# Two mixtures of 32 experts in two halves of the tokens, an attention in steps of two key tiles, and ScalarE loops over single heads

## The edit

In a1 a step holds two key tiles, so four score chunks, two turns of maxima and the products with v of both tiles; the products now stand ahead of the step's last score chunk, as they did in a2, and 12 instead of 8 turns of maxima run ahead of the first head's steps. ScalarE's loop has one head in its body instead of two, in both attentions. In m3 and m4 the tokens are sorted in two halves of 1,024 with slots of their own: 64 tiles for each half, 128 in all, or 32 groups. The inversion and the gathers are gone: GpSimd scatters the rows of the first half to their slots in DRAM in the dispatch phase (32 indirect DMAs) and those of the second in the phase of the experts (32 more), and plain DMAs bring the groups in. When the groups of the first half are stored, GpSimd gathers the 32 rows of that half into buffers that are held, still in the phase of the experts; the phase behind it gathers the other 32. The slots in DRAM are filled with zeros once, by 16 DMAs of GpSimd, early in a1's score phase. The routing of m3 and m4 computes its counts by half.

```diff
@@ -85,8 +86,9 @@
         self.U = units
         self.G = NC4 // units
         self.W = P // self.G
-        self.STEPS = units * NT
-        self.CH = self.STEPS * self.G
+        self.B = units
+        self.STEPS = units * NT // self.B
+        self.CH = self.STEPS * self.B * self.G
         self.MPS = 32 // self.STEPS
 
         self.terms = [(0, 0), (0, 1), (1, 0)]
...
-    AHEAD = 12 if sh.MPS == 2 else 8
+    AHEAD = 12
+    B, QS, UNIT_STEPS = sh.B, sh.B * sh.G, NT // sh.B
     LEAD = MCH + AHEAD + 1
...
             copy_v(1, 1)
+            if blanks is not None:
+                pool.memset(blank[:, :, :], 0.0).then_inc(blank_set, 1)
+                pool.wait_ge(blank_set, 1)
+                for x_slots in blanks:
+                    for part in x_slots.rearrange("(j i p) d -> j p i d", i=BLANK, p=P):
+                        pool.dma_start(part, blank[:, :, :]).then_inc(blanked, 16)
 
             def one(h, par, kind, loads):
                 if kind == "loop":
@@ -363,6 +376,8 @@
                     copy_v(h + 2, par)
 
             run_rounds(pool, one)
+            if blanks is not None:
+                pool.wait_ge(blanked, 16 * (L1_MOE.TILES // BLANK))
...
             def probs_v(h, par, s):
 
-                kt = s % NT
-                pe.wait_ge(exp_done, h * CH + (SBANKS + G * (s + 1)))
-                if kt == 0:
-
-                    pe.wait_ge(o_copied, h * U + (s // NT + 1))
+                pe.wait_ge(exp_done, h * CH + (SBANKS + QS * (s + 1)))
+                if s % UNIT_STEPS == 0:
+
+                    pe.wait_ge(o_copied, h * U + (s // UNIT_STEPS + 1))
                 if s == 0:
                     pe.wait_ge(v_in, h + 1)
-                for g in range(G):
-                    last = pe.matmul(ps_o[g * W:(g + 1) * W, :], vh[par][:, kt, :], probs[:, (s * G + g) % SLOTS, :],
-                                     start=(kt == 0), stop=(kt == NT - 1))
+                for b in range(B):
+                    kt = s % UNIT_STEPS * B + b
+                    for g in range(G):
+                        last = pe.matmul(ps_o[g * W:(g + 1) * W, :], vh[par][:, kt, :],
+                                         probs[:, (s * QS + b * G + g) % SLOTS, :],
+                                         start=(kt == 0), stop=(kt == NT - 1))
                 last.then_inc(pv_done, 1)
 
             def step(h, par, s, between, before, loads_of, after_v=False):
@@ -428,27 +445,17 @@
                     pe.wait_ge(maxrow_in[par], loads_of * ROWS_LOAD)
 
                 between = list(between)
-                if sh.tiled:
-                    late = between[2:] if after_v else []
-                    early = between[:2] if after_v else between
-                    for g in range(G - 1):
-                        score_chunk(h, par, s * G + g)
-                        if g < len(early):
-                            early[g]()
-                    if before:
-                        probs_v(*before)
-                    score_chunk(h, par, s * G + G - 1)
-                    for turn_now in late:
-                        turn_now()
-                    return
-                for g in range(G):
-                    score_chunk(h, par, s * G + g)
-                    if between:
-                        between.pop(0)()
-                while between:
-                    between.pop(0)()
+                late = between[2:] if after_v else []
+                early = between[:2] if after_v else between
+                for q in range(QS - 1):
+                    score_chunk(h, par, s * QS + q)
+                    if q < len(early):
+                        early[q]()
                 if before:
                     probs_v(*before)
+                score_chunk(h, par, s * QS + QS - 1)
+                for turn_now in late:
+                    turn_now()
 
...
             def exps(h, s):
-                for q in range(s * G, (s + 1) * G):
+                for q in range(s * QS, (s + 1) * QS):
                     act.wait_ge(s_done, h * CH + (q + 1))
-                    if q == s * G:
+                    if q == s * QS:
 
                         act.wait_ge(pv_done, h * STEPS + (s + 1))
                     act.activation(probs[:, q % SLOTS, :], ps_s[:, q % SBANKS, :], ACT.Exp,
                                    scale=scale).then_inc(exp_done, 1)
 
...
-            def copy_out(h, par, unit):
-
-                act.wait_ge(pv_done, h * STEPS + (FREE_STEPS + (unit + 1) * NT))
-                act.copy(o_sb[unit if U == 2 else par][:, :], ps_o[:, :]).then_inc(o_copied, 1)
-
-            def one(h, par, kind, loads):
+            def copy_out(h, unit):
+
+                act.wait_ge(pv_done, h * STEPS + (FREE_STEPS + (unit + 1) * UNIT_STEPS))
+                act.copy(o_sb[unit][:, :], ps_o[:, :]).then_inc(o_copied, 1)
+
+            def one(h, kind):
                 for s in range(1, STEPS):
                     exps(h, s)
-                    if s == NT:
-                        copy_out(h, par, 0)
+                    if U == 2 and s == UNIT_STEPS:
+                        copy_out(h, 0)
                 if kind != "last":
                     exps(h + 1, 0)
-                copy_out(h, par, U - 1)
+                copy_out(h, U - 1)
 
             exps(0, 0)
-            run_rounds(act, one)
+            with act.Fori(0, H - 2) as i:
+                one(i, "loop")
+            one(H - 2, "second last")
+            one(H - 1, "last")
...
-    def __init__(self, sc, ms, place, weight, y_dram, x_sb):
-        self.RING = 16
-        self.K, self.place, self.weight, self.y_dram, self.x_sb = ms.K, place, weight, y_dram, x_sb
-        self.got = sc.sb("got", [P, self.RING, D])
-        self.row_in = [sc.sem(f"row_in{i}") for i in range(self.RING)]
+    def __init__(self, sc, ms, place, weight, y_dram, x_sb, got):
+        self.K, self.place, self.weight, self.y_dram, self.x_sb, self.got = ms.K, place, weight, y_dram, x_sb, got
+        self.parts = ms.PARTS
+        self.HELD = N // P // ms.PARTS * ms.K if ms.PARTS > 1 else 0
+        self.row_in = [sc.sem(f"row_in{t}") for t in range(NT)]
         self.added = sc.sem("added")
 
     def rows(self, c):
@@ -649,24 +659,27 @@
 
     def pool(self, pool, c):
         for n, t, k in self.rows(c):
-            if n >= self.RING:
-
-                pool.wait_ge(self.added, n - self.RING + 1)
-            pool.indirect_dma_start(self.got[:, n % self.RING, :], None, self.y_dram,
-                                    bass.IndirectOffsetOnAxis(ap=self.place[:, k, t:t + 1], axis=0))\
-                .then_inc(self.row_in[n % self.RING], 16)
+            if n >= self.HELD:
+                gather_row(pool, self, n, t, k).then_inc(self.row_in[t], 16)
 
     def dve(self, dve, c):
         for n, t, k in self.rows(c):
-            dve.wait_ge(self.row_in[n % self.RING], 16 * (n // self.RING + 1))
+            if n >= self.HELD and k == 0:
+                dve.wait_ge(self.row_in[t], 16 * self.K)
             if k:
                 dve.wait_ge(self.added, n)
             w = self.weight[:, t, k:k + 1] if self.K > 1 else 0.5
-            dve.scalar_tensor_tensor(self.x_sb[:, t, :], self.got[:, n % self.RING, :], w, self.x_sb[:, t, :],
+            dve.scalar_tensor_tensor(self.x_sb[:, t, :], self.got[:, n, :], w, self.x_sb[:, t, :],
                                      ALU.mult, ALU.add).then_inc(self.added, 1)
 
     def wait_x(self, eng, c):
...
+def gather_row(pool, c, n, t, k):
+
+    return pool.indirect_dma_start(c.got[:, n, :], None, c.y_dram[n * c.parts // (NT * c.K)],
+                                   bass.IndirectOffsetOnAxis(ap=c.place[:, k, t:t + 1], axis=0))
...
-        most = (N * top + experts * (P - 1)) // P
-        self.TILES = -(-most // 4) * 4
+        self.PARTS = 2 if top > 1 else 1
+        most = (N * top // self.PARTS + experts * (P - 1)) // P
+        self.PART_TILES = -(-most // 4) * 4
+        self.TILES = self.PART_TILES * self.PARTS
...
-            sp.dma_start(xn_dram.rearrange("(t p) d -> p t d", p=P), xn[:, :, :]).then_inc(xn_out, 16)
+            if PARTS == 1:
+                sp.dma_start(xn_dram.rearrange("(t p) d -> p t d", p=P), xn[:, :, :]).then_inc(xn_out, 16)
             if sync_start:
                 sync_start(sp)
...
+
+
+class Slots:
+
+
+    def __init__(self, sc, ms, xn, place, x_slots):
+        self.ms, self.xn, self.place, self.x_slots = ms, xn, place, x_slots
+        self.x_in = [sc.sb(f"x_in{i}", [P, 4, D]) for i in range(4)]
+        self.scattered = [sc.sem(f"scattered{i}") for i in range(ms.PARTS)]
+        self.brought = [sc.sem(f"brought{i}") for i in range(4)]
+
+    def scatter(self, pool, part):
+        for t in range(part * NT // self.ms.PARTS, (part + 1) * NT // self.ms.PARTS):
+            for k in range(self.ms.K):
+                pool.indirect_dma_start(self.x_slots[part], bass.IndirectOffsetOnAxis(ap=self.place[:, k, t:t + 1], axis=0),
```

(147 more changed lines are left out.)

14 lines of the change are left out of this document (8 added, 6 removed).

## What the kernel has to compute

```python
x = x + 0.5 * L0_ffn(layernorm(x))   # m1: 8 experts, top 1
x = x + L0_attn(layernorm(x))        # a1: softmax(q k^T * scale) v over all 2,048 tokens
x = x + 0.5 * L0_ffn(layernorm(x))   # m2
x = x + 0.5 * L1_ffn(layernorm(x))   # m3
x = x + L1_attn(layernorm(x))        # a2: the same shape of work, 16 heads
x = x + 0.5 * L1_ffn(layernorm(x))   # m4

# L1_ffn
scores = softmax(flat @ router_w.T + router_bias)
topk_scores, topk_idx = top_k(scores, 4)
topk_scores = topk_scores / topk_scores.sum(axis=1, keepdims=True)
h = silu(einsum('nd,ehd->neh', flat, gate_w)) * einsum('nd,ehd->neh', flat, up_w)
out = (take(einsum('neh,edh->ned', h, down_w), topk_idx) * topk_scores).sum(axis=1)
out = out + silu(flat @ sgate_w.T) * (flat @ sup_w.T) @ sdown_w.T
```

## The kernel as it stood

| what | value |
| --- | --- |
| median of 3 runs | 2301.63 us (2300.85 to 2302.19) |
| the profiled execution's own time | 2301.09 us |
| its span in the trace | 2299.2 us |
| TensorE busy | 1780.1 us, 77% |
| VectorE busy | 1447.6 us, 63% |
| ScalarE busy | 1107.0 us, 48% |
| GpSimd busy | 424.2 us, 18% |
| mean granted clock of TensorE | 0.881 |

### Its profile

The page is one execution under the profiler, slowest core; times in us unless marked ns, Lnnn a source line. Parts: engine busy times, 40 slices in busy tenths (PEclk is TensorE's granted clock), DMA queues, the critical chain, the costliest instruction groups (busy, mean ns, idle before and its releaser), DMA issues. The chain is left out here.

```text
span 2299.2 us, 35505 instructions
## 1 busy us (share of the span) xinstructions
PE 1780.1 (77%) x10196; PEld 786.8 (34%) x10196; DVE 1447.6 (63%) x2554; ACT 1107.0 (48%) x2198; POOL 424.2 (18%) x488
## 2 busy tenths in 40 slices
PE   3977999999999587378613599999999998567730
PEld 3952222222222487248611022222222222335630
DVE  5446666666661444756345989999999994474422
ACT  1532355555566243114201078888888888412310
POOL 1231000000000022147464200000000000017736
PEclk9987799999999798598856599999999999788965
DMA  4123011100100111315632110110101010004642
GB/s 179 34 53 96 28 29 29 28 14 14 28 14 1 40 31 32 139 28 173 121 99 62 21 32 17 26 23 20 29 17 29 21 23 2 19 6 117 149 87 63
DMA packets 87563, 113.39 MB, mean 49 GB/s; under 512 B 16609, under 2 KB 67041, under 8 KB 86706
## 3 DMA queue, kind: packets, MB, share of 16 engines
q1 hardware_dynamic: 74674, 86.12, 12.7%
q0 software_dynamic: 12800, 26.24, 6.3%
HBM read 72.26 MB, written 27.46 MB: 43 GB/s over the span
## 5 line engine op out<-in xcount | busy, mean ns | idle before, releaser
L534 DVE TENSOR_REDUCE a2s_half_max<-a2s_ps_m 128x1 f32<-128x1024 f32 x512 | 597.0, 1218 | 33.5 <-PE a2s_ps_m L382 29.3
L504 ACT ACTIVATE a2s_probs<-a2s_ps_s 128x512 f32<-128x512 f32 x1024 | 534.7, 603 | 169.3 <-PE a2s_ps_s L406 168.3
L534 DVE TENSOR_REDUCE a1s_half_max<-a1s_ps_m 128x1 f32<-128x1024 f32 x256 | 311.5, 1224 | 166.1 <-PE a1s_ps_m L382 165.3
L504 ACT ACTIVATE a1s_probs<-a1s_ps_s 128x512 f32<-128x512 f32 x512 | 294.6, 597 | 249.3 <-PE a1s_ps_s L406 241.0
L406 PE MATMUL a2s_ps_s<-a2s_sq,a2s_sk 64*128 64x512 f16 x1024 | 298.3, 387 | 19.7 <-ACT a2s_probs L504 18.2
L419 PE MATMUL a1s_ps_o<-a1s_probs,a1s_vh 128*64 128x512 f32 x1024 | 277.8, 621 | 0.4 <-ACT a1s_o_sb L510 0.2
L419 PE MATMUL a2s_ps_o<-a2s_probs,a2s_vh 128*32 128x512 f32 x2048 | 274.6, 608 | 0.8 <-ACT a2s_probs L504 0.7
L382 PE MATMUL a2s_ps_m<-a2s_mk,a2s_mq 64*128 64x512 f16 x1024 | 211.7, 402 | 56.8 <-DVE a2s_half_max L534 34.9
L406 PE MATMUL a1s_ps_s<-a1s_sq,a1s_sk 98*128 98x512 f16 x512 | 192.3, 388 | 3.7 <-ACT a1s_probs L504 3.7
L406 PEld LDWEIGHTS a2s_ps_s<-a2s_sq,a2s_sk 64*128 64x128 f16 x1024 | 74.8, 93 | 321.5 <-ACT a2s_probs L504 291.1
L382 PE MATMUL a1s_ps_m<-a1s_mk,a1s_mq 96*128 96x512 f16 x512 | 170.4, 418 | 14.8 <-DMA a1s_mk<-parts_k 8.2
(11 more groups left out here) (488 smaller groups left out, 2285.1 us busy)
## 6 DMA issues: line engine op xcount, KB each, us to landing
all_experts<-in_L_experts SPq DMA_DIRECT2D x1, 6144.0 KB, 20.4
m3g_x_in<-m3g_x_places SPq DMA_DIRECT2D x24, 256.0 KB
y_by_expert<-m3e_y SPq DMA_DIRECT2D x24, 256.0 KB, 3.2
m4g_x_in<-m4g_x_places SPq DMA_DIRECT2D x24, 256.0 KB, 3.2
y_by_expert<-m4e_y SPq DMA_DIRECT2D x24, 256.0 KB
all_experts<-in_L_w SPq DMA_DIRECT2D x1, 4104.0 KB
xn_rows<-all_xn SPq DMA_DIRECT2D x4, 1024.0 KB, 5.1
a2s_mq<-parts_q SPq DMA_DIRECT2D x128, 32.0 KB
```

What stands on the lines that cost most here:

```text
L504: act.activation(probs[:, q % SLOTS, :], ps_s[:, q % SBANKS, :], ACT.Exp, scale=scale).then_inc(exp_done, 1)
L534: dve.reduce_max(half_max[:, of, c // 2, c % 2:c % 2 + 1], ps_m[:, slot, :], AX.X).then_inc(m_used, 1)
```

## Forecast, written ahead of the run

It took TensorE to bound a1, and GpSimd's indirect DMAs to bound m3, m4 and what follows them. Savings of 22 (a1) + 40 (m4) + 38 (m3) = 100 us gave 2200 us, range 2155 to 2245.

## On the chip

Change in run time: -6.5%.

The changed kernel takes 2151.68 us (2151.15 to 2155.99) against 2301.24 us before, a ratio of 0.9355 (95% interval 0.9339 to 0.9371).

A forecast was written before the change was run, and what follows sets the result against it.

The forecast's parts named there:

- Behind the mixtures: Behind m3 and m4: 32 of 64 gathers at 1.25 us move under the second half's experts, 40 us saved in m4.
- The experts' pace: m4's experts: about 3.8 us a group without gathers instead of 4.94, 32 groups taking 129 us instead of 114, 15 lost.
- What stalled the old groups: Experts before the change: GpSimd's four gathers to a group set 4.94 us a group, TensorE busy for 3.5.
- Dispatch: m4's dispatch, 68 us: without the inversion, 32 scatters of 1.25 us, 40 us, beside the shared expert; 15 us saved.
- a1's steps: a1: 0.2 us for each of 128 changes saved, 25 us, less some 3 us for four more turns and zeros.
- ScalarE's loops: Attention: the loops lie off the path in a2, where VectorE leads; no gain counted for them.
- The sum: Whole kernel: 22 us from a1, 40 from m4 and 38 from m3, 100 us saved.

## Afterwards

### Why the prediction was right in its direction and too small

**The main cause.** The kernel went from 2301.24 to 2151.68 us, where 2200 had been forecast. Of the 149.6 us, 110.2 come from the two halves: with all tokens in one part (so 24 groups in place of 32, and no result gathered before the experts end) and everything else as changed, the kernel took 2261.86 us instead of 2151.68. Both kernels issue 128 indirect DMAs for each mixture, one every 1.25 us; the halves put 32 scatters and 32 gathers of each mixture under the experts of the other half. The 32 gathers of results moved under the experts are alone worth 82.4 us: with all 64 behind the experts again the kernel took 2234.11 us. The other 39.4 us are 17.5 in a1 and some 22 for scattering in place of inverting the sorting and gathering.

**Behind the mixtures: right.** The prediction moved 32 of the 64 gathers behind each mixture under the experts, at 1.25 us each, for 40 and 38 us. The end became 39.2 us shorter, the phase behind m3 39.1. They did stay hidden, by little: in m4 the last of the gathers under the experts was issued 4.5 us before the experts ended.

**The experts' pace: the step that failed most.** The prediction took 3.8 us for a group without gathers and lost 15 us in each mixture by eight more groups. A group took 3.1 us, and 32 groups took 104.2 and 104.3 us where 24 had taken 107.4 and 107.1: 3 us won. The 3.5 us of TensorE for a group had been read from one stretch of 60 us, which mixed groups at full pace with stalled ones, at a granted clock of 0.89 in the mean; and the 4.94 us of that stretch could not hold for the phase, as 24 groups of 4.94 us make 118.6 us, more than the 107.1 that they took. A stretch of 20 us shows what the mean hid: 182 matmuls, 28 to a group, at a granted clock of 1.00 (2.4 GHz) with the gathers running, so 3.1 us was there to be read before. Traffic was no obstacle: the 3.1 us hold in the changed kernel at a DMA share of 0.77.

**What stalled the old groups: missed.** The prediction put the whole loss down to GpSimd's gathers coming every 1.25 us. That held for the groups in the middle, at 4 to 6 us. Near the end something else stalled them: in each mixture two groups followed the one before only after 9 to 14 us (between the starts of their transposes). The last 14 tiles held no token, and their gathers read the row of token 0 for every one of 128 places, at 0.57 us a packet of four rows instead of 0.14. With different rows for these tiles alone, the kernel before took 22.4 us less, and no group came later than 6.3 us behind the one before. The change ended this too, since empty slots are no longer gathered.

**Dispatch: right in kind, too small.** 15 us were counted for each dispatch without the inversion, by no sum from rows; the way to the first group shrank by 23.3 and 24.6 us. In m4 GpSimd's scatters begin 0.7 us after the start and are issued within 40.6 us; the shared expert, no longer mixed with the inversion, ends last, 45.4 us after the start on TensorE and 46.1 on VectorE.

**a1's steps: right in kind, too large; ScalarE's loops: missed.** 22 us were forecast for the steps, from an estimate of 0.2 us for each pair of key tiles less 3 us for a later start and the zeros. A pair takes 3.71 us instead of 3.96, so a head's 16 pairs save 4.0 us; but from head to head only 2.6 us are saved (61.9 us instead of 64.5), so the transitions cost 1.4 us more, and the first exponential comes 4 us later. With the old steps put back a1's scores took 11.9 us longer, the kernel 14.3 us. Another 5.6 us of a1 came from the loops over single heads, which the prediction had set aside by looking at a2 alone. They are worth more in the finished change: with loops over pairs of heads put back, the kernel took 21.7 us more, 16.8 of it in a2's scores, although the kernel before ran a2 with such loops and lost nothing. So the worths of the parts do not add up: the loop's jump cost ScalarE nothing, 3.3 us or about 2 us, depending on the program around it. The Trainium skill says, in the page "Runtime: NRT & Kernel Launch", section "Instruction fetch mechanics", that a taken branch to a place outside the window of instructions held forces a fetch before execution goes on. The trace agrees: 30 packets of instructions ran on one queue in 500 us of a2 with pairs of heads, and none with single heads. In the kernel before, too, that queue ran two packets around each of the two gaps in a1, and none in 500 us of a2, where its jumps left no gap. That the queue is ScalarE's is inferred from these times. The page speaks of blocks of 16 KiB; on that queue a packet had 8 KB (0.25 MB in 30), so here the measurement decides.

**The sum.** The prediction had 0 us for dispatch and experts together, where 53.9 were won (26.5 and 27.4), 78 behind them, where it was 78.3, and 22 in a1, where it was 17.5. The first of these makes the miss of 50 us between 100 us forecast and 149.6 measured; a1 took 4.5 us of it back. What remains open is why the packets that read one row repeatedly are slow, and why the same loop's jump is dear in one program and free in another; neither was tried.

### What to carry to other kernels

Where one engine issues DMAs one after the other at a fixed price, splitting the work in two parts can pay where the other part's computation stands over them, even at a third more tiles: here 16 more groups of 3.1 us cost 50 us in two mixtures, and 160 us of issue went off the path. Read a pace from several short stretches and not from one mean, and look for a stretch in which the engine is busy without a gap. Give the padding of a gather different rows, or none. And look behind a loop's jump for idle time that waits for nothing: here a body of one head had none, and one of two heads cost the changed kernel 21.7 us.

### What was not expected of the hardware

- Indirect gathers of 128 times the same row of 512 bytes: 0.57 us a packet of 2 KB, against 0.14 us with different rows.
- The jump of ScalarE's loop over two heads: 3.3 us of idle time at each of two jumps in a1 before, none in a2 before, and about 2 us at each of six jumps in a2 once other parts of the program had changed; single heads showed no such gap.
